# Transposes by VectorE blocks and a DRAM scratch in place of DMA transposes, in an attention and low-rank feed-forward kernel

**Profile.** The page is one execution under the profiler, slowest core; times in us unless marked ns, Lnnn a source line. Parts: engine busy times, 40 slices in busy tenths (PEclk is TensorE's granted clock), DMA queues, the critical chain, the costliest instruction groups (busy, mean ns, idle before and its releaser), DMA issues.

```text
span 1678.3 us, 33015 instructions; the slowest of 8 cores (1671.3 to 1678.3 us)
## 1 busy us (share of the span) xinstructions
PE 1632.8 (97%) x9936; PEld 768.7 (46%) x9936; DVE 892.1 (53%) x1689; ACT 967.9 (58%) x3029; POOL 479.2 (29%) x345
## 2 busy tenths in 40 slices
PE   5999999999999999999999999999999999999987
PEld 2444444444444444444444444444444444444433
DVE  3255364454635546465564646646466474755553
ACT  4535655556565565656566565565655656566573
POOL 2014132232222223133232223223233241332343
PEclk9999999999999999999999999999999999999998
DMA  9984536254361534535244362533535344341334
GB/s 192 182 168 110 142 73 138 70 108 126 73 170 39 135 99 100 134 74 149 63 107 123 73 170 40 136 97 97 137 66 135 81 98 130 78 121 38 102 69 108
DMA packets 290391, 182.58 MB, mean 109 GB/s; under 512 B 263600, under 2 KB 263600, under 8 KB 288688
## 3 DMA queue, kind: packets, MB, share of 16 engines
q1 hardware_dynamic: 287200, 163.18, 40.6%
q0 software_dynamic: 3024, 17.30, 5.7%
HBM read 95.51 MB, written 33.55 MB: 77 GB/s over the span
## 4 chain that ended last, share of the span: by engine, by line
PE 82%; ACT 7%; DVE 4%; issue 3%; DMA 2%; POOL 0%; DVEq 0%; SPq 0%; ACTq 0%; POOLq 0%; another core or an unknown queue 0%
PE B L450 22%; PE B L578 13%; PE B L590 12%; PE B L548 12%; PE B L462 10%; ACT Ex L956 4%; PE B L552 3%; PE B L531 2%; PE B L493 2%; PE B L438 2%; DVE negm L788 2%; PE B L524 2%; DMA U<-L_ffn_U 1%; PE B L510 1%; ACT L956 1%
## 5 line engine op out<-in xcount | busy, mean ns | idle before, releaser
L956 ACT ACTIVATE Ex<-B,negm 128x128 bf16<-128x128 f32 x992 | 353.1, 381 | 371.5 <-DVE negm L788 371.3
L395 POOL TENSOR_TENSOR Ex<-Ex,rz 128x1024 bf16<-128x1024 bf16 x124 | 235.0, 1895 | 848.4 <-DVE rz L814 848.4
L936 ACT ACTIVATE H_rot<-B,small 128x512 bf16<-128x512 f32 x480 | 326.5, 687 | 169.7 <-PE B L578 169.1
L578 PE MATMUL B<-P_fm,V 128*128 128x512 bf16 x1024 | 297.4, 379 | 1.0 <-DVE P_fm L751 1.0
L590 PE MATMUL B<-H_rot,U 128*128 128x512 bf16 x960 | 278.2, 379 | 0.4 <-DMA U<-L_ffn_U 0.4
L548 PE MATMUL B<-wo,attn 128*128 128x512 bf16 x1024 | 248.3, 386 | 11.6 <-ACT attn L973 4.6
L408 POOL TENSOR_TENSOR out_st<-out_st,bob 128x1024 f32<-128x1024 f32 x64 | 150.3, 2355 | 296.2 <-DMA out_st<-L_attn_hidden_states 292.5
L462 PE MATMUL B<-wv,xn_fm 128*128 128x512 bf16 x960 | 226.8, 379 | 0.0
L450 PE MATMUL B<-xn_fm,wq 128*128 128x512 bf16 x960 | 219.3, 379 | 2.5 <-ACT q_fm L943 2.0
L956 ACT ACTIVATION_READ_ACCUMULATOR Ex<-B,negm 128x1 f32 x992 | 218.6, 220 | 0.0
L450 PE MATMUL B<-xn_fm,wk 128*128 128x512 bf16 x960 | 216.9, 379 | 0.0
(11 more groups left out here) (95 smaller groups left out, 1635.3 us busy)
## 6 DMA issues: line engine op xcount, KB each, us to landing
out_st<-L_attn_hidden_states SPq DMA_DIRECT2D x64, 512.0 KB, 4.9
out<-out_st SPq DMA_DIRECT2D x64, 512.0 KB, 3.3
x_ring<-L_attn_hidden_states SPq DMA_DIRECT2D x57, 512.0 KB, 8.6
x_ring<-L_attn_hidden_states POOLq DMA_DIRECT2D x7, 512.0 KB, 28.6
V<-L_ffn_V POOLq DMA_DIRECT2D x2, 1024.0 KB, 24.3
U<-L_ffn_U POOLq DMA_DIRECT2D x2, 1024.0 KB, 30.2
wq<-L_attn_wq POOLq DMA_DIRECT2D x2, 1024.0 KB, 37.5
wk<-L_attn_wk POOLq DMA_DIRECT2D x2, 1024.0 KB, 48.8
```

The lines of the kernel that those rows point to most:

```text
L395: gp.tensor_tensor(e, e, rz1[:, 8 * (n % 2):8 * (n % 2) + 8].unsqueeze(2) .to_broadcast([128, 8, 128]), ALU.mult).then_inc(p_norm, 1)
L578: mm = pe.matmul(out[:], V1[:, (g * 2 + rc) * 128:(g * 2 + rc + 1) * 128], P_fm[:, rc * 512:(rc + 1) * 512], start=(rc == 0), stop=(rc == 1))
L936: ac.activation(h_of(i, g), B[b][:], AF.Gelu_apprx_tanh, bias=b1_f[:, g:g + 1]).then_inc(read[b], 1)
L956: ex = ac.activation(ex_of(n)[:, (4 * r + p) * 128:(4 * r + p + 1) * 128], B[S_EVEN + r][:, p * 128:(p + 1) * 128], AF.Exp, bias=negm[:, o ...
```

**Old kernel.**

| | value |
|---|---|
| median time | 1679.67 us |
| profiled execution, span of the slowest core | 1678.3 us |
| spans of the 8 cores | 1671.3 to 1678.3 us |
| TensorE busy (matmul) | 1632.8 us, 97% |
| VectorE busy | 892.1 us, 53% |
| ScalarE busy | 967.9 us, 58% |
| GpSimd busy | 479.2 us, 29% |
| chain that ended last: TensorE / ScalarE / VectorE / DMA | 82% / 7% / 4% / 2% |
| DMA packets; under 512 B | 290391; 263600 |
| granted TensorE clock, core 3 | 0.994 |

**Computes.**

```python
xn = layernorm(x)                               # x: (8, 8192, 1024) float32
q, k, v = xn@wq.T+bq, xn@wk.T+bk, xn@wv.T+bv    # 16 heads of 64, chunks of 128 tokens
intra = softmax(q k^T / 8) v                    # within each chunk
km, vm = k.mean, v.mean over each chunk
inter = softmax(causal(q km^T / 8)) vm          # against the chunk means
P = xn @ U1                                     # rank 256
F = gelu(P @ V1 + b1) @ U2 @ V2 + b2            # 4096 wide inside
out = x + ((intra + inter) @ wo.T + bo) + F
```

**Modification.** Every DMA transpose of the steady passes goes. VectorE turns each 32x32 block (`blocks(n)` for the attention weights, `xn_blocks(t)` for normalised x), a plain DMA writes the result to a DRAM scratch, and four plain DMAs read it back with block rows and block columns exchanged. The token order inside a transposed tile is permuted, so the matmuls read their operand in strided pieces (`at_cols`, `xn_cols`), and x is loaded with every fourth row to a tile. The x ring shrinks from four tiles to two, the layernorm's statistics and applications are spread over the slots, and `v_out` and `av_out` go from VectorE to ScalarE in the attention stage. The products with v and the transposes by TensorE of the first two passes stay.

```diff
 LAG = 3
-XR = 4
+XR = 2
 RR = 3
...
@@ -142,6 +142,8 @@
     identb_c = nc.inline_tensor(np.eye(128, dtype=BF), name="c_identb")
     selm = np.zeros((128, 127), dtype=BF)
     selm[:, 63] = 1.0 / 128
+    scr = ap(nc.dram_tensor("scr", [2, 128, 1536], BF16, kind="Internal"))
+    scr_x = ap(nc.dram_tensor("scr_x", [128, 4096], BF16, kind="Internal"))
...
@@ -155,7 +157,9 @@
     V2 = sb("V2", [128, 2048], BF16)
     x_ring = sb("x_ring", [128, XR * 1024], F32)
     out_st = sb("out_st", [128, RR * 1024], F32)
-    xn_tm = sb("xn_tm", [128, 2 * 1024], BF16)
+    xn_tm = sb("xn_tm", [128, 1024], BF16)
+    xn_bl = sb("xn_bl", [128, 4096], BF16)
+    TT = sb("TT", [128, 1536], BF16)
     xn_fm = sb("xn_fm", [128, 4096], BF16)
     q_fm = [sb(f"q_fm{j}", [128, 4096], BF16) for j in range(2)]
     k_fm = [sb(f"k_fm{j}", [128, 4096], BF16) for j in range(2)]
...
     def x_tile(t):
-        return x_ring[:, (t % XR) * 1024:(t % XR + 1) * 1024]
+        if t < 8 and t % 4 >= 2:
+            return xn_bl[:].bitcast(F32)[:, (t % 4 - 2) * 1024:(t % 4 - 1) * 1024]
+        return x_ring[:, t % 2 * 1024:(t % 2 + 1) * 1024]
 
     def st_tile(u):
...
+    def xn_cols(i, ec):
+
+        return xn_of(i)[:].rearrange("p (s e f) -> p e s f", s=4, e=8)[:, ec]
+
+    def xn_slot(t):
+
+        return TT[:, 0:1024] if t < 8 and t % 2 else xn_tm[:]
+
+    def at_cols(n, blk):
+
+        return at_of(n).rearrange("p (q k b) -> p k q b", q=4, k=12)[:, blk]
 
     last = 8 * (nsc - 1)
 
...
     def turn_before(n):
 
-        return turn_of(n - 4 if n >= last + 2 else n - 2)
+        return v_t, (n - 4 if n >= last + 2 else n - 2) + 1
 
...
@@ -287,20 +311,24 @@
         def _(sp):
             def load_x(t):
                 if t < 4 * nsc:
-                    sp.wait_ge(v_xn, t - XR + 1)
-                    sp.dma_start(out=x_tile(t),
-                                 in_=x_h[t * 128:(t + 1) * 128, :]).then_inc(d_x[t % XR], 16)
-
-            def turn_xn(t):
-
-                st, sl = t % 4, t % 2
-                if st == 0:
-                    sp.wait_ge(*full_of(("p", t // 4 - 1, 1)))
-                    sp.wait_ge(*full_of(("v", t // 4 - 1, 7)))
-                sp.wait_ge(v_xn, t + 1)
-                sp.dma_start_transpose(
-                    out=xn_fm[:].rearrange("p (ec f) -> p ec f", ec=8)[:, :, st * 128:st * 128 + 128],
-                    in_=xn_tm[:, sl * 1024:(sl + 1) * 1024]).then_inc(d_xt[sl], 16)
+                    i, j = t // 4, t % 4
+                    sp.wait_ge(v_xn, t - 1)
+                    sp.dma_start(out=x_tile(t), in_=x_h[512 * i:512 * i + 512, :].rearrange(
+                        "(q j) e -> j q e", j=4)[j]).then_inc(d_x[t % 2], 16)
+
+            def turn_xn(i):
+
+                sp.wait_ge(v_tx, 4 * i - 4)
+                if i > 2:
+                    sp.wait_ge(d_xt, 64 * (i - 2))
+                sp.dma_start(out=scr_x, in_=xn_bl[:]).then_inc(d_wx, 16)
+                sp.wait_ge(*full_of(("p", i - 1, 1)))
+                sp.wait_ge(*full_of(("v", i - 1, 7)))
+                sp.wait_ge(d_wx, 16 * (i - 1))
+                for c in range(4):
+                    sp.dma_start(out=xn_fm[32 * c:32 * c + 32, :].rearrange("a (p f) -> a p f", p=4),
+                                 in_=scr_x.rearrange("(p a) (c f) -> c a p f", p=4, c=4)[c]
+                                 ).then_inc(d_xt, 16)
 
             def load_res(u):
...
@@ -311,14 +339,19 @@
 
             def turn(n):
 
-                sp.wait_ge(p_norm, n + 1)
-                sp.wait_ge(p_a2, n + 1)
+                sp.wait_ge(v_t, n + 1)
+                if n >= 2:
+                    sp.wait_ge(*turn_of(n - 2))
+                sp.dma_start(out=scr[n % 2], in_=TT[:]).then_inc(d_w, 16)
                 if n > last + 1:
                     sp.wait_ge(*full_of(("av", n - 2)))
                 elif n and n <= last:
                     sp.wait_ge(*full_of(("av", n - 1)))
-                sp.dma_start_transpose(out=at_of(n).rearrange("p (b r) -> p b r", b=12),
-                                       in_=ex_of(n)).then_inc(d_tr[n % 2], 16)
+                sp.wait_ge(d_w, 16 * (n + 1))
+                for c in range(4):
+                    sp.dma_start(out=at_of(n)[32 * c:32 * c + 32, :].rearrange("a (p f) -> a p f", p=4),
+                                 in_=scr[n % 2].rearrange("(p a) (c f) -> c a p f", p=4, c=4)[c]
+                                 ).then_inc(d_at[n % 2], 16)
 
             def store(u):
                 for half in range(2):
...
@@ -336,19 +369,19 @@
             for i in range(nsc):
                 if i:
                     if i + 1 < nsc:
-                        for t in range(4 * i + 4, 4 * i + 8):
-                            turn_xn(t)
+                        turn_xn(i + 1)
                     store(4 * i - 2)
                     store(4 * i - 1)
                     load_res(4 * i + 1)
                     load_res(4 * i + 2)
-                    for t in range(4 * i + 8, 4 * i + 12):
-                        load_x(t)
+                    load_x(4 * i + 8)
+                    load_x(4 * i + 9)
                 for s in range(8):
                     turn(8 * i + s)
+                    if s in ((1, 2) if i else (2, 3)):
+                        load_x(4 * i + 10 + s - (1 if i else 2))
                     if i == 0 and s < 2:
-                        load_x(8 + 2 * s)
-                        load_x(9 + 2 * s)
+                        load_x(8 + s)
                         load_res(s)
                     elif i == 0 and s == 2:
                         load_res(2)
...
@@ -523,14 +555,14 @@
                 for p in range(4):
                     pe.matmul(B[AVB][:, p * 128:(p + 1) * 128],
                               vm_bd[:, (4 * hf + p) * 128:(4 * hf + p + 1) * 128],
-                              at_of(n)[:, 1024 + p * 128:1024 + (p + 1) * 128],
+                              at_cols(n, 8 + p),
                               start=(p == 0), stop=False, skip_group_check=True)
                 for p in range(4):
                     for r in range(2):
                         f = (4 * hf + p) * 128 + r * 64
                         mm = pe.matmul(B[AVB][64 * r:64 * r + 64, p * 128:(p + 1) * 128],
                                        v_tile(c)[:, f:f + 64],
-                                       at_of(n)[:, (4 * r + p) * 128:(4 * r + p + 1) * 128],
+                                       at_cols(n, 4 * r + p),
                                        start=False, stop=True, skip_group_check=True)
                 mm.then_inc(full[AVB], 1)
 
...
@@ -708,28 +739,56 @@
             def ln_stats(t):
                 st = t % 4
                 st6 = bns[:, 12 * (t % 2):12 * (t % 2) + 12]
-                if t == 0 or t >= 8:
-                    ve.wait_ge(d_x[t % XR], 16 * max(1, t // XR - (t % XR > 0)))
+                if t >= 8:
+                    ve.wait_ge(d_x[t % 2], 16 * ((t - 8) // 2 + 1 + (t % 2 == 0)))
+                elif t == 0:
+                    ve.wait_ge(d_x[0], 16)
                 elif t == 4:
                     ve.wait_ge(d_xp[0], 16)
                 else:
-                    ve.wait_ge(d_xp[t % XR], 16 * (t // XR + 1))
-                if st == 0 and t:
+                    ve.wait_ge(d_xp[t % 4], 16 * (t // 4 + 1))
+                if t >= 8:
+                    ve.wait_ge(v_xn, t - 3)
+                elif st == 0 and t:
                     ve.wait_ge(v_xn, t)
                 ve.bn_stats(st6[:, 0:6], x_tile(t)[:, 0:512])
                 after_own(ve.bn_stats(st6[:, 6:12], x_tile(t)[:, 512:1024]))
                 ve.bn_aggr(mv[:, 2 * st:2 * st + 2], st6).then_inc(v_stat, 1)
 
             def ln_apply(t):
-                st, sl = t % 4, t % 2
-                ve.wait_ge(s_rstd, t // 4 + 4 if t >= 4 else t + 1)
-                if t >= 10:
-                    ve.wait_ge(d_xt[sl], 16 * (t // 2 - 4))
+                st = t % 4
+                ve.wait_ge(s_rstd, rstd_count(t))
+                if t > 8:
+                    ve.wait_ge(v_tx, t - 8)
                 elif t >= 2:
                     ve.wait_ge(*full_of(("xnt", t - 2)))
-                ve.tensor_scalar(xn_tm[:, sl * 1024:(sl + 1) * 1024], x_tile(t),
+                ve.tensor_scalar(xn_slot(t), x_tile(t),
                                  mv[:, 2 * st:2 * st + 1], rstd[:, st:st + 1],
                                  ALU.subtract, ALU.mult).then_inc(v_xn, 1)
+
+            def xn_blocks(t):
+
+                ve.wait_ge(v_xn, t + 1)
+                if t == 8:
+                    ve.wait_ge(v_xn, 8)
+                elif t % 4 == 0:
+                    ve.wait_ge(d_wx, 16 * (t // 4 - 2))
+                out = xn_bl[:].rearrange("p (c e b j) -> p j e c b", c=4, e=8, j=4)
+                ve.transpose(out[:, t % 4], xn_tm[:].rearrange("p (e c a) -> p e c a", e=8, c=4)
+                             ).then_inc(v_tx, 1)
+
+            def blocks(n):
+
+                if n:
```

(92 more changed lines are left out.)

**Predicted.** The prediction took TensorE to bound the kernel before and VectorE's longer attention slots after: 12 us lost in each of 15 passes, 180 us, less a few early, plus a few in the last pass, giving 1855 us, range 1770 to 1920.

**Effect.** The kernel now needs 22.1% more time.

The kernel became slower: 2067.31 us in the median of 4 runs (2050.43 to 2117.7) against 1679.23 us, a ratio of 1.2212 with a 95% interval of 1.2187 to 1.2236.

A forecast was written before the change was run, and what follows sets the result against it.

The forecast's parts named there:

- the price of a pass: Attention stage of each of 15 passes: VectorE's longer slots cost 12 us.
- the sum: Whole kernel: 12 us in each of 15 passes, 180 us, less a few early; 1855 us in all.
- the bond by which TensorE was to follow VectorE: Attention slots: TensorE runs ahead only until its next scores need the exponentials, which end 4.2 us behind the maxima.
- TensorE bound the kernel before, so taking transfers away gains nothing: Attention slot: TensorE's scores start every 8.46 us with no idle time between, so removing transfers gains next to nothing.
- blocks(n) ends 8.45 us behind the maxima: VectorE's attention slot: block transposes of 1.1 and 0.55 us wait for GpSimd, done at +7.29, and end at about +8.45.
- Eight slots take about 79 us on VectorE against 65 on TensorE: Attention stage of a pass: VectorE's slots of 9.05 to 11.3 us take about 79 us, TensorE's about 65.
- TensorE can run ahead until the next scores need the exponentials: Attention slots: TensorE's lead over VectorE ends where scores need the exponentials, 4.2 us behind the maxima.
- 12 us of loss in each of 15 passes, 180 in all: Attention stages: VectorE's longer slots lose 12 us a pass, 180 us over 15 passes.
- The two DMAs in series: Attention slots: the products with v now wait for two DMAs in series; no separate size was given.
- Less in the early passes: Early passes: a few us come off the 180 us, because their second product is shorter.
- ScalarE stays off the path with its two new evictions: Attention slot: ScalarE takes on 1.2 us but has 4.34 us idle before its exponentials, so it stays off the path.

**Why the prediction was wrong.**

The direction was right, and so was the place of the loss, VectorE's queue in the attention stage. The size was off by more than a factor of two: 1855 us was predicted, within 1770 to 1920, and about 2051 us was measured (median of all runs 2067.31).

The step that failed is the price of a pass, 12 us of loss in its attention stage and next to nothing elsewhere. Measured were 18.2 us in each of thirteen middle attention stages, 81 us more in all than the 156 predicted for them; 57 us in the feed-forward stages, where the sum had none; 46.7 us in the first attention stage, where it had less than 12; and about 30 us in the last stages, where it had about 15. Beside it, the bond by which TensorE was to follow VectorE was the wrong one.

The main cause of the measured outcome is the in-order queue of VectorE in the attention stage. The 32x32 block transposes of the attention weights, which the change added there, stand right behind the reciprocals and wait for GpSimd's product, with every later eviction and the next slot's maxima behind them. With those transposes alone left out, the weights still going through DRAM, the kernel took 1840.3 us, 211 us less. With the DMA transposes of the weights put back and VectorE's work kept, it still took 2014.4 us. A good part of the effect is the place of the instructions and not their work: in that second kernel, moving them to the end of VectorE's slot gave 1905.0 us, 109 us less, about a third of that kernel's loss, and VectorE's idle time ahead of them fell from 164 to 50 us.

Point by point:

- *TensorE bound the kernel before, so taking transfers away gains nothing.* Right: no stage behind the first scores became shorter.
- *blocks(n) ends 8.45 us behind the maxima.* Near: 8.59 us in the slot at 804.25 (812.84 follows it). The transposes take 1.25 and 0.67 us, estimated at 1.1 and 0.55.
- *Eight slots take about 79 us on VectorE against 65 on TensorE.* Mis-sized. Measured slots are 9.9, 12.4, 11.7, 9.1, 10.7, 10.7, 9.2 and 9.2 us, 83 together. The block transpose of x takes 2.45 us and was priced at 1.1, from another instruction over 1024 elements; the two slots with it are 1.1 and 1.0 us longer than predicted, half of the 4 us. And TensorE's attention stage had been 63.4 us. The difference is thus about 20 us and not 14.
- *TensorE can run ahead until the next scores need the exponentials.* This step failed. Those waits come to 13.1 us in the whole run. The tighter bond is the ring of four PSUM banks: most slots fill five (chunk-mean scores, two of q or k, v, output or P), so the product for v needs the bank of the previous slot's output or P, and the output product the bank of this slot's chunk-mean scores. VectorE empties both; these waits come to 144 us, 25 of them in pass 0. So TensorE follows VectorE nearly one to one: its middle attention stages are 81.6 us. For the sum the wrong bond mattered little: of the gap between the two engines the prediction took 12 of 14 us as loss, and 18.2 of 20 were measured.
- *12 us of loss in each of 15 passes, 180 in all.* It was 18.2 us in each middle attention stage, and another 4.1 us in each feed-forward stage, which the sum didn't hold. In the pass looked at, TensorE waits 2.30 us there for the weights of the pass's last slot, and runs at the lower clock behind it, which costs about 1.6 us more (an estimate from the rows on the granted clock below). The longer way is not needed for this: with the DMA transposes of the weights put back the stage took 42.4 us, and in the one looked at TensorE waited 2.32 us for VectorE's eviction of the attention result.
- *The two DMAs in series.* They were named and left inside the 12 us. In the slot at 804.25 us the write to DRAM is issued at 813.05 and the last of the four reads ends its issue at 817.19 us; with the median of 2.2 us from there to landing (an estimate), the weights are in place at about 819.4, 6.3 us after the first issue, against 3.7 us for the DMA transpose. With the DMA transposes of the weights put back the kernel took 37 us less, beside the long slots. Without any transposes on VectorE and with the first x loads early it took 1814 us, 7.8% over the start (about 131 us), and TensorE waited 85 us for these transfers. The rest of the 131 us was not traced to a cause.
- *Less in the early passes.* The opposite: the first attention stage lost the most, 46.7 us, as two loads of x are issued behind scratch round trips and VectorE waits 11 us in its queue for each. With these loads issued ahead of the first slot the stage took 91.2 us and not 112.4.
- *ScalarE stays off the path with its two new evictions.* The trace agrees in the slot looked at: it idles 5.44 us ahead of its exponentials at 815.80 us, waiting for the maxima. This was not tried by itself.

**What to carry to other kernels.**

Before work is moved onto an engine that is half busy, write down its queue for one turn of the loop and the moment at which each input arrives: an instruction that waits in the middle of an in-order queue charges its wait to all behind it. How far a faster engine may run ahead is set by whoever empties its buffers, so count the fills per turn against the banks of the ring. A consumer that needs its result in the next turn, as here over DMA, sets a second limit: moving the producer to the end of the turn fills the wait and delays the transfer. Here the same move gave 109 us where no transfer hung on it, and 33 us where one did.

**What the runs showed of the hardware.**

**A block transpose of 1024 columns has two prices.** Of the weights it takes 1244 ns, of x 2456 ns, both bf16 over 128 partitions. The first writes runs of 32 adjacent elements, the second writes every fourth element, as four tiles are interleaved. The output step is the visible difference; it was not varied by itself. The Trainium skill (VectorE: DVE Perf Modes, The three transpose paths) gives 311 ns for a 128x128 bf16 transpose in 32x32 blocks on VectorE. An eighth of the two times here is 307 ns for x and 156 ns for the weights. No instruction of that size ran here: from the weights' transposes of 512 columns (670 ns) and 1024 (1244 ns) one of 128 would take about 240 ns, an estimate, which is below the figure.

**A TENSOR_SCALAR of VectorE is held up beside an instruction of GpSimd.** The application of the layernorm takes 0.77 to 0.81 us alone; in the timeline of after it also takes 2.97, and with the DMA transposes put back and the block transposes at the end of the slot 1.94 (the last two rows):

```profile
834.88 2.97 DVE L765 TENSOR_SCALAR xn_tm<-x_ring,mv,rstd 128x1024 bf16<-128x1024 f32 x1
834.95 2.35 POOL L441 TENSOR_TENSOR out_st<-out_st,bob 128x1024 f32<-128x1024 f32 x1 [1.31 <-DMA out_st<-L_attn_hidden_states]
...
840.51 0.81 DVE L765 TENSOR_SCALAR xn_tm<-x_ring,mv,rstd 128x1024 bf16<-128x1024 f32 x1
...
843.59 1.89 POOL L423 TENSOR_TENSOR Ex<-Ex,rz 128x1024 bf16<-128x1024 bf16 x1 [9.26 <-DVE rz L867]
844.09 1.94 DVE L761 TENSOR_SCALAR xn_tm<-x_ring,mv,rstd 128x1024 bf16<-128x1024 f32 x1
```

Both times it ends 0.55 us behind the end of GpSimd's instruction, at 837.85 against 837.30 and at 846.03 against 845.48. The Trainium skill (SBUF — State Buffer, Who interferes with whom) says that VectorE's tensor_scalar can enter modes in which it shares a pair of ports with GpSimd, and that whichever instruction is issued first then blocks the other for its whole length. These rows agree in the length of the delay; which was issued first they don't show. It matters for reordering: the application came beside GpSimd's product only where the block transposes no longer stood between them.

**The granted clock fell where TensorE had waited.** The window of after behind the 2.30 us wait at 840.28 us (busy us and counts of each engine, then granted clock, DMA share, GB/s), and rows of its timeline:

```profile
838.00:846.00 8.00, 5.72 (x28) 2.48 (x29) 6.18 (x4) 2.40 (x4) 0.00 (x0) 0.79 0.29 95
```

```profile
836.10 0.59 PE L610 MATMUL B<-P_fm,V 128*128 128x512 bf16 x2
836.53 0.59 PE L622 MATMUL B<-H_rot,U 128*128 128x512 bf16 x2
...
840.28 0.38 PE L556 MATMUL B<-AT,vm_bd 128*128 128x128 bf16 x4 [2.30 <-DMA AT<-scr]
...
841.03 1.03 PE L610 MATMUL B<-P_fm,V 128*128 128x512 bf16 x2
...
844.31 0.60 PE L610 MATMUL B<-P_fm,V 128*128 128x512 bf16 x2
```

The pair of matmuls at 841.03 us is at the lower level, 1.2 GHz: 1.03 us and not the 0.59 of the same pair at 836.10. Four such pairs lie between 841.03 and 844.31 us and take 3.28 us; at the 0.43 us from start to start of 836.10 and 836.53 they would take 1.7, so the lower clock costs about 1.6 us here, an estimate. Over the run the granted clock is 0.949 on this core, and was 0.994 on the slowest core before. How much of the whole loss this adds to the waits was not measured by itself.
